# Merged experts and scan: the turned layer norm copied by ScalarE alone, B's third copy ahead of the token weighting, every second inputs product on VectorE

**Profile.** The page is one execution under the profiler, slowest core; times in us unless marked ns, Lnnn a source line. Parts: engine busy times, 40 slices in busy tenths (PEclk is TensorE's granted clock), DMA queues, the critical chain, the costliest instruction groups (busy, mean ns, idle before and its releaser), DMA issues. The chain is left out here.

```text
span 1174.1 us, 16462 instructions
## 1 busy us (share of the span) xinstructions
PE 892.4 (76%) x4956; PEld 650.9 (55%) x4956; DVE 867.6 (74%) x1504; ACT 609.9 (52%) x1217; POOL 536.2 (46%) x416
## 2 busy tenths in 40 slices
PE   6556756999896999999999966577777734775744
PEld 2122225887784898988989851344444423464523
DVE  5898987788866678788788768887787336465665
ACT  5535525323334777777777735435544222453435
POOL 0676632454544564554645212257778610453022
PEclk8788996999998899999999966789999857887858
DMA  4000006011101100000000030034555420000001
GB/s 108 1 1 0 1 15 239 27 45 36 36 18 45 28 17 26 27 13 27 15 26 13 2 121 1 24 84 114 116 125 125 102 49 10 1 1 2 3 1 36
DMA packets 39538, 49.24 MB, mean 42 GB/s; under 512 B 7664, under 2 KB 32128, under 8 KB 38752
## 3 DMA queue, kind: packets, MB, share of 16 engines
q1 hardware_dynamic: 33344, 39.71, 11.3%
q0 software_dynamic: 6144, 8.92, 4.5%
HBM read 40.87 MB, written 7.75 MB: 41 GB/s over the span
## 5 line engine op out<-in xcount | busy, mean ns | idle before, releaser
L590 POOL TENSOR_TENSOR ssm_dbu<-ssm_du,ssm_b_sb 128x1024 f32<-128x1024 f32 x31 | 73.9, 2384 | 59.8 <-ACT ssm_b_sb L533 36.0
L2078 POOL TENSOR_TENSOR attn_k<-attn_kg,attn_rk 128x512 fp32r<-128x512 f32 x32 | 41.3, 1289 | 127.9 <-ACT attn_rk L1988 111.9
L1605 DVE TENSOR_TENSOR_SCAN mix_state<-bank,mix_dbu 128x1024 f32<-128x1024 f32 x32 | 73.2, 2288 | 25.0 <-POOL mix_dbu L1508 21.8
L280 PE MATMUL bank<-moe_xt,moe_w1s 128*128 128x512 f32 x288 | 76.3, 416 | 7.8 <-ACT moe_act L867 7.8
L655 DVE TENSOR_TENSOR_SCAN ssm_state<-bank,ssm_dbu 128x1024 f32<-128x1024 f32 x32 | 73.0, 2282 | 8.1 <-ACT bank L523 5.5
L894 ACT CAST moe_hid<-moe_scaled 128x512 fp32r<-128x512 f32 x48 | 28.4, 620 | 97.2 <-DVE moe_scaled L1010 97.2
L1508 POOL TENSOR_TENSOR mix_dbu<-XN,mix_b_sb 128x1024 f32<-128x1024 f32 x24 | 68.2, 2844 | 18.1 <-ACT mix_b_sb L1414 13.3
L2008 ACT ACTIVATE attn_probs<-bank,attn_shift,attn_rq 128x256 f32<-128x256 f32 x128 | 71.5, 566 | 5.1 <-DVE attn_shift L2127 4.2
L1520 POOL DMA_INDIRECT sum_rows<-mix_y,mix_row x32 | 51.1, 1598 | 49.4 <-ACT mix_y L1429 35.2
L280 PEld LDWEIGHTS bank<-moe_w2s,moe_hid 128*128 128x128 f32 x576 | 72.2, 191 | 1.9
L280 PE MATMUL bank<-moe_w2s,moe_hid 128*128 128x256 f32 x576 | 72.8, 283 | 0.0
(11 more groups left out here) (397 smaller groups left out, 2507.7 us busy)
## 6 DMA issues: line engine op xcount, KB each, us to landing
mix_gu<-in_gu SPq DMA_DIRECT2D x32, 256.0 KB, 3.3
moe_w<-in_w SPq DMA_DIRECT2D x24, 256.0 KB, 2.6
attn_wqkv<-in_wqkv SPq DMA_DIRECT2D x16, 256.0 KB, 2.7
mix_down<-in_down SPq DMA_DIRECT2D x32, 128.0 KB, 2.1
moe_wraw<-in_up SPq DMA_DIRECT2D x2, 1024.0 KB, 12.5
moe_wraw<-in_down SPq DMA_DIRECT2D x2, 1024.0 KB, 14.4
attn_wo<-in_wo SPq DMA_DIRECT2D x16, 128.0 KB, 2.5
X<-in_x SPq DMA_DIRECT2D x2, 512.0 KB, 5.9
```

What stands on the lines that cost most here:

```text
L280: ins = nc.tensor.matmul(out, x(i), y(j), start=not into and first and n == 0, stop=into or (last and n == len(terms) - 1), skip_group_che ...
L590: nc.gpsimd.tensor_tensor(dbu[:, r, :, :], du[:, :, columns(h)], b_sb[:, r, :].unsqueeze(1).to_broadcast([P, 2, HALF]), ALU.mult).then_inc ...
L1605: nc.vector.tensor_tensor_scan(flat(state[:, n % 2, :, :]), flat(c.bank[:, DECAY:DECAY + 2, :]), flat(dbu[:, n % 2, :, :]), 0.0, ALU.mult, ...
```

**Timings so far.**

- median of 3 runs: 1174.62 us
- profiled execution: its own time / its span: 1176.06 us / 1174.1 us
- mean granted TensorE clock: 0.876 of full speed
- TensorE matmul busy: 892.4 us (76%)
- VectorE busy: 867.6 us (74%)
- ScalarE busy: 609.9 us (52%)
- GpSimd busy: 536.2 us (46%)
- the merged stage: first layer norm instruction of VectorE: 682.87 us
- first scan / last scan start: 728.26 / 916.06 us

**Reference program.**

```python
# experts: L1_ffn
scores = softmax(layernorm(x) @ w_cls.T); top 8 of (scores + bias) per token
buf[e] = the tokens that picked expert e (at most 128)
y[e] = (silu(buf[e] @ w_gate[e]) * (buf[e] @ w_up[e])) @ w_down[e]
x = x + sum of w * y, times (1 + weight of the null experts)
# scan: L2_xattn, on ctx; needs x only for its gate z
u = silu(conv(ctx @ in_proj.T) + conv_b); dt, B, C = u @ x_proj
delta = softplus(dt @ dt_proj + dt_proj_b)
state = state * exp(delta * A) + (delta * u) * B     # per position, 16 states
y = sum over states of state * C + D * u
x = x + y * silu(layernorm(x))
```

**Patch.** ScalarE takes over VectorE's two copies of the turned layer norm and does all four, both halves ahead of the second Silu; TensorE waits on ScalarE's count alone. ScalarE's copy of B for step 2 moves ahead of the weighting of the tokens. VectorE forms the inputs product of every even step (16 of 32) instead of every fourth (8 of 32); GpSimd forms the other 16 instead of 24.

```diff
-        on_vector = lambda n: n % 4 == 0
+        on_vector = lambda n: n % 2 == 0
@@ TensorE
-            ln.wait_xt(pe)
+            pe.wait_ge(ln.xt_ready_a, NH * KD)
@@ ScalarE
             def copy_turned_xn(h):
-                a.wait_ge(ln.xt_in_psum, 2 * h + 2)
-                nc.scalar.copy(c.XNT[:, 1, columns(h)], c.bank[:, TURN_XN[h] + 1, :]).then_inc(ln.xt_ready_a, 1)
+                for kt in range(KD):
+                    a.wait_ge(ln.xt_in_psum, 2 * h + kt + 1)
+                    nc.scalar.copy(c.XNT[:, kt, columns(h)], c.bank[:, TURN_XN[h] + kt, :]).then_inc(ln.xt_ready_a, 1)
...
             activate(0, 0)
             copy_turned_xn(0)
+            copy_turned_xn(1)
             activate(0, 1)
-            copy_turned_xn(1)
             activate(1, 0)
             activate(1, 1)
...
             decays(1)
+            copy_b(2)
             weigh_tokens()
-            copy_b(2)
@@ VectorE
-            def copy_turned_xn(h):
-                v.wait_ge(ln.xt_in_psum, 2 * h + 1)
-                nc.vector.tensor_copy(c.XNT[:, 0, columns(h)], c.bank[:, TURN_XN[h], :]).then_inc(ln.xt_ready_v, 1)
...
             other_taps(0, 1)
-            copy_turned_xn(0)
             other_taps(1, 0)
-            copy_turned_xn(1)
             other_taps(1, 1)
```

**Forecast.** Each part was priced by its own limit: VectorE's copy before the logits, GpSimd's product behind the scatter in the steady loop, VectorE at step 13. Sum -3.9 + 1.2 + 1.2 - 1.1 = -2.6 us, so 1172.0 us, range 1168.5 to 1175.5.

**Effect.** Faster: a run takes 0.8% less time than it did.

The kernel after takes 1166.74 us (median of 6 runs) against 1176.08 us before (6 runs); the ratio is 0.992, 95% interval 0.990 to 0.994. It is faster by about 9.3 us where 2.6 us were forecast.

A forecast was written before the change was run, and what follows sets the result against it.

The forecast's parts named there:

- the front of the stage: Merged stage before the scan: ScalarE's four copies let the logits, and so the scan, start about 3.9 us earlier; -3.9 us.
- the scan loop: The prediction's loop part, from the first scan on: a loss of 1.3 us in all.
- Steps 1 to 8: Early loop: B's third copy and step 2's VectorE product, 1.22 us, delay the token lists the experts need; about +1.2 us.
- Step 13: Loop step where VectorE also finishes delta and is the limit: one more product costs 1.2 us.
- The steady loop: Four steps take 21.70 us against 21.73; nothing gained, as GpSimd's product still waits behind the scatter.
- The rival that was feared: VectorE already bounds the loop, eight further products add 9.8 us, about 1180.5 us; slower by over 0.3%: chance 0.08.
- the scattered gains outside it: Scattered loop steps elsewhere give back about 1 us, entered in the sum as -1.1 us.

**Why the prediction was wrong.**

**The direction and the main place were right, the size was not: 9.3 us gained, 2.6 forecast.** The forecast had -3.9 us for the front of the stage and +1.3 us for the scan loop; measured were -7.6 us up to the first scan and -2.1 us from there on. The main cause of the gain is the front: TensorE's logits start 3.8 us earlier, and they and the projection behind them run at full clock instead of half. With ScalarE's four copies of the turned layer norm alone, and the inputs products and the order of B's copy as before, the kernel took 0.991 of before (0.988 to 0.994), and the first scan came 7.58 us earlier, exactly as in the whole change.

**Step that failed: that the logits start about 3.9 us earlier and the scan therefore begins about 3.9 us earlier.** The start was right: 3.80 us. That the scan begins earlier by just as much was not. The durations behind it were taken over from the trace of before, where the logits took 7.09 us and the projection 3.69 us. These were durations at half clock. TensorE stood idle for 4.54 us ahead of the logits, the granted clock fell (0.68 over the idle stretch, 0.50 over the logits), and closing the gap to 0.73 us, by taking the two copies from VectorE, whose convolution taps stood before them, kept it at 1.00: logits 3.79 us, projection 1.92 us. So the term was -7.6 us, not -3.9. Two runs show it from both sides. In the kernel before, with nine useless 128x256 matmuls in the gap and no start moved, logits and projection also fell to 3.79 and 1.92 us, the first scan came 5.02 us earlier, and the kernel took 0.997 (0.995 to 0.999) of before. In the kernel after, with the logits held back until the last convolution tap, so that TensorE idled again (5.66 us), the logits took 7.06 us and the gain was gone (1.001 of before, 0.998 to 1.004): the wait put off their start by 4.92 us and the first scan by 8.46 us.

The two parts do not simply add. With the gap filled the clock alone gave 5.0 us, and the earlier start then added only 2.6 us to it: after the change the logits end at 695.46 us, but VectorE is busy with its own taps until 696.45 us and starts the reduction only then. So the second half of the step, that VectorE stands idle until the logits come, held in the kernel before (4.97 us of waiting) and no longer after. At half clock the logits would still have been the last to end (10.35 + 7.09 = 17.4 us into the stage, the taps 15.1), and the earlier start alone would have given about the 3.8 us forecast; this last figure is an estimate from these rows, no run has the early start at half clock.

The Trainium skill, in TensorE: Matmul & The Clock Gate, What's actually happening, says that TensorE's clock is set by how busy the engine has lately been, with 1.2 GHz as its idle state. The trace agrees: 0.50 of 2.4 GHz behind the 4.54 us of idleness, 1.00 behind 0.73 us.

**Steps 1 to 8: forecast +1.2 us, measured -1.9 us** (first scan to ninth scan, 57.25 to 55.39 us). VectorE's product for step 2 does delay the splitting of the places, but the third scan had waited 2.72 us for GpSimd's product, which could not start before B's copy, and that copy stood behind the token weighting; the wait is gone, and the third scan comes 0.5 us earlier. These are the third scans, before and after; what is waited for after is ScalarE's decays, which come behind the token weighting:

```profile
746.11 2.29 DVE L1605 TENSOR_TENSOR_SCAN mix_state<-bank,mix_dbu 128x1024 f32<-128x1024 f32 x1 [2.72 <-POOL mix_dbu L1508]
...
736.47 2.29 DVE L1602 TENSOR_TENSOR_SCAN mix_state<-bank,mix_dbu 128x1024 f32<-128x1024 f32 x1 [1.08 <-ACT bank L1408]
```

The product for step 6 fills time in which VectorE had waited 1.69 us for the tanh, and step 5 fell from 5.62 to 4.97 us. Step 6 fell from 9.13 to 8.52 us too, and steps 2 and 3 changed by -1.5 and +1.5 us; these were not traced to a cause. The forecast added a VectorE product to the path without looking for the wait next to it.

**Step 13: forecast +1.2 us, measured -0.9 us, and +1.0 us in the step behind it.** VectorE there finishes delta, and was taken for the limit of the step. Before, by the timeline of VectorE and GpSimd:

```profile
817.29 2.92 POOL L1508 TENSOR_TENSOR mix_dbu<-XN,mix_b_sb 128x1024 f32<-128x1024 f32 x1
...
818.41 0.29 DVE L1619 SCALAR_TENSOR_TENSOR mix_both<-mix_tanh,bank 128x128 f32<-128x128 f32 x1 [1.28 <-ACT mix_tanh L1424]
...
818.93 2.36 DVE L1583 TENSOR_TENSOR mix_delta<-mix_relu,mix_delta 128x1024 f32<-128x1024 f32 x1
```

After:

```profile
804.72 1.22 DVE L1594 TENSOR_TENSOR mix_dbu<-XN,mix_b_sb 128x1024 f32<-128x1024 f32 x1
...
806.12 0.29 DVE L1616 SCALAR_TENSOR_TENSOR mix_both<-mix_tanh,bank 128x128 f32<-128x128 f32 x1 [0.18 <-ACT mix_tanh L1425]
...
806.87 1.23 DVE L1584 TENSOR_TENSOR mix_delta<-mix_relu,mix_delta 128x1024 f32<-128x1024 f32 x1
...
814.73 2.29 DVE L1602 TENSOR_TENSOR_SCAN mix_state<-bank,mix_dbu 128x1024 f32<-128x1024 f32 x1 [0.94 <-POOL mix_dbu L1509]
```

The product of 1.22 us fills the wait for ScalarE's tanh, which fell from 1.28 to 0.18 us, and so costs almost nothing. The same addition takes 2.36 us beside GpSimd's product and 1.23 us without it. The longer one ends at 821.29 us, 1.1 us behind the end of GpSimd's product (817.29 + 2.92 = 820.21 us), as if it had done its work only then. Taking the product from GpSimd took that away. In the next step GpSimd's product is late again (0.94 us), and the gain is used up. The Trainium skill, in SBUF — State Buffer, Who interferes with whom, says that a VectorE instruction with two SBUF inputs and a GpSimd instruction that reads SBUF exclude each other; the rows of before agree: the addition beside GpSimd's product is the long one.

**The steady loop: forecast 21.70 us for four steps, measured 21.70 us.** The chain of scatter, then GpSimd's product, holds every second step, so neither idle time of VectorE (16.2 us left of 21.8) nor eight products fewer on GpSimd bought anything there. The rival that was feared, eight products of 1.22 us on the path, did not come about, and the scattered gains outside it were of the size forecast (ninth to fourteenth scan 28.22 to 26.88 us). With the products and B's copy changed and the copies of the layer norm left as before, the kernel took 0.998 (0.996 to 0.999) of before.

**Not foreseen: single long steps.** Every profiled kernel but the one before shows one or two steps of 7.1 to 7.6 us among the last twelve of the loop, where that one has none over 5.9. Up to the sixteenth scan the kernel after had won 3.1 us (98.65 to 95.60 us); from there to the last scan it lost 3.0 (89.15 to 92.11), with two such steps alone costing 3.8 (7.14 to 9.26 us and 5.63 to 7.30 us). In the windows read of such steps, the granted clock was below 1.00 (0.86 to 0.90), where it was 1.00 in the same steps before. In the kernel with ScalarE's copies alone, where 5.88 us stood before (first row before, second row with the copies alone):

```profile
855.62:861.50 5.88, 5.02 (x23) 2.99 (x22) 3.97 (x5) 2.70 (x6) 3.98 (x2) 1.00 0.53 97
...
843.72:851.30 7.58, 6.62 (x25) 3.69 (x23) 3.97 (x5) 2.74 (x6) 3.99 (x2) 0.86 0.42 89
```

In the kernel after, one step that had taken 7.14 us took 9.26 us:

```profile
830.56:839.82 9.26, 8.45 (x29) 4.44 (x27) 3.98 (x6) 2.79 (x7) 3.96 (x2) 0.89 0.39 90
```

They fell on other steps in each kernel, and so the stretch from the first scan on varied between 234.8 and 241.3 us without a pattern that the edits explain; it was 2.06 us shorter after than before and 2.6 us shorter with only the products and B's copy changed. In both, 2.0 us of that lie behind the last scan, where the edits changed nothing and one or two of the last experts met a granted clock of 1.00 instead of 0.50 to 0.57; whether the edits bring that about or it varies by itself is not shown. The profiles are single executions, and even the start of the stage, ahead of which nothing was changed, lies between 680.54 and 682.87 us in them. How much of the gain of 0.2% belongs to the earlier copy of B and how much to the products on VectorE was not tried. Nor was it found what sets off a low clock inside the loop.

**What to carry to other kernels.**

Before a wait of TensorE is priced, read the granted clock of the stretch behind it: where it is about 0.5, closing the gap can be worth the earlier start plus up to half of the TensorE work that follows on the path. Here the two came to 3.8 and 5.1 us and gave 7.6, as another engine's work then ended last. A duration in a profile holds for the clock, and for the neighbour on the other engine, with which it was measured; when a change takes either away, the row has to be priced anew. And a copy that TensorE waits for belongs on an engine that is free then: VectorE's copy took 0.68 us but stood behind 2.30 us of taps.

**What the runs showed of the hardware.**

- Useless matmuls can pay: nine 128x256 fp32 matmuls in a gap of 4.54 us (4.05 us of work) brought the logits from 7.09 to 3.79 us and the whole kernel to 0.997 of before (0.995 to 0.999).
- The slowing is not only of streaming. Beside the logits matmuls of 64 columns TensorE was loading weights all the time (PEld 7.08 us of 7.08), and the same 32 loads too went at almost twice the speed at full clock: 3.73 us of 3.73.
- The clock did not rise at once: after the held-back logits had kept TensorE busy for 7.10 us at 0.50, the 3.70 us behind them still had 0.61 on average.
- The clock costs time also where TensorE is busy only part of it: one of the last experts, behind the loop, took 5.50 us at 0.50 in the kernel before (TensorE busy for 3.67 us) and 4.00 us at 1.00 in the kernel after (busy for 2.02 us).
- VectorE's 128x1024 addition with both inputs in SBUF took 1.23 us by itself and 2.36 us when it met GpSimd's product.
